# Attention weights split in two parts: the unrounded exponential kept in PSUM instead of SBUF

### Which function is being tuned?

```python
q = (x @ Wq); k = (context @ Wk); v = (context @ Wv)      # 16 heads of 64
sim = jnp.einsum('bhid,bhjd->bhij', q, k) * SCALE         # 8 x 16 x 56 x 1500
attn = jax.nn.softmax(sim, axis=-1)
out = jnp.einsum('bhij,bhjd->bhid', attn, v)
```

### Which lines change?

ACT now writes the rounded exponential to `p_hi` first, and then writes the unrounded exponential over the scores in PSUM, in `sc[t % 2]`. DVE subtracts `p_hi` from `sc` and not from `p_full`; `p_full` is gone. PE's wait before it writes new scores into `sc[t % 2]` was for the exponentials of tile `g-2`, and is now for the subtraction of tile `g-2`. ACT no longer waits for that subtraction.

```diff
-        p_full = [sb(f"p_full{i}", [KP, Q]) for i in range(2)]
...
                     act.wait_ge(scores_ready, g + 1)
-                    wait(act, plo_ready, g - 1)
-                    act.activation(p_full[t % 2][:].rearrange("k (s q) -> k s q", s=2), sc[t % 2][0:KP, :, 0:QH],
+                    wait(act, pv_done, g - 2)
+                    act.activation(p_hi[t % 3][:].rearrange("k (s q) -> k s q", s=2), sc[t % 2][0:KP, :, 0:QH],
                                    ACT.Exp)
                     if (t, 2) in plan and plan[(t, 2)][0] == "transpose":
                         context_hi(b + 1, 1 - par, base + number[(t, 2)], plan[(t, 2)][1])
-                    wait(act, pv_done, g - 2)
-                    act.activation(p_hi[t % 3][:].rearrange("k (s q) -> k s q", s=2), sc[t % 2][0:KP, :, 0:QH],
-                                   ACT.Exp).then_inc(phi_ready, 1)
+                    act.activation(sc[t % 2][0:KP, :, 0:QH], sc[t % 2][0:KP, :, 0:QH], ACT.Exp).then_inc(phi_ready, 1)
...
                 dve.wait_ge(phi_ready, g + 1)
                 wait(dve, pv_done, g - 2)
-                dve.tensor_tensor(p_lo[t % 3][:], p_full[t % 2][:], p_hi[t % 3][:].bitcast(F32),
+                dve.tensor_tensor(p_lo[t % 3][:].rearrange("k (s q) -> k s q", s=2), sc[t % 2][0:KP, :, 0:QH],
+                                  p_hi[t % 3][:].bitcast(F32).rearrange("k (s q) -> k s q", s=2),
                                   ALU.subtract).then_inc(plo_ready, 1)
...
-                    wait(pe, phi_ready, g - 1)
+                    wait(pe, plo_ready, g - 1)
                     scores(g, t, par, 0)
```

### What does the profiler show before the change?

How to read it: one execution, slowest core, us unless ns; L and a number is a source line. 1 busy time by engine, 2 the same in 40 slices (tenths; PEclk the granted TensorE clock), 3 DMA queues, 4 the chain that set the end, 5 groups by cost and what they waited for, 6 DMA issues and landing times.

```text
span 410.6 us, 6309 instructions
## 1 busy us (share of the span) xinstructions
PE 375.9 (92%) x1981; PEld 313.6 (76%) x1981; DVE 300.2 (73%) x462; ACT 226.7 (55%) x315; POOL 86.3 (21%) x95
## 2 busy tenths in 40 slices
PE   4999869898999899999998998999989989999964
PEld 2668748686888688788886886988868878888853
DVE  1787778597789768967898789669977896655422
ACT  1555436663676467635764766357636763577600
POOL 8348240220013120400321204003302040002000
PEclk9999959998999899999999999999989999999995
DMA  7710000100002000200010002000200000001000
GB/s 186 176 50 2 1 0 2 56 2 0 0 3 76 14 2 3 91 0 2 0 66 24 0 0 90 0 0 0 77 13 0 0 34 0 0 2 50 1 2 6
DMA packets 8469, 10.61 MB, mean 26 GB/s; under 512 B 2820, under 2 KB 6460, under 8 KB 8452
## 3 DMA queue, kind: packets, MB, share of 16 engines
q1 hardware_dynamic: 7310, 9.30, 7.7%
q10 hardware_dynamic: 1142, 1.09, 1.0%
HBM read 10.08 MB, written 0.25 MB: 25 GB/s over the span
## 4 chain that ended last, share of the span: by engine, by line
PE 80%; issue 8%; DVE 8%; ACT 2%; DMA 1%; POOL 0%; DVEq 0%; POOLq 0%; SPq 0%
PE sc L1011 31%; PE acc L1011 30%; PE mx L1011 15%; PE mx L1089 2%; DVE max_part L860 2%; DVE x L808 1%; DVE p_lo L877 1%; DMA x_sb<-in_x_dram 1%; ACT ct_hi L609 1%; DVE phi L758 1%; DVE feat_max L748 0%; DMA q_hi<-max_row 0%; ACT p_full L641 0%; DVE merged L792 0%; PE acc L1265 0%
## 5 line engine op out<-in xcount | busy, mean ns | idle before, releaser
L641 ACT ACTIVATE p_full<-sc 125x896 f32<-125x896 f32 x96 | 88.4, 920 | 120.1 <-PE sc L1011 119.9
L877 DVE TENSOR_TENSOR p_lo<-p_full,p_hi 125x896 fp32r<-125x896 f32 x96 | 124.6, 1298 | 18.7 <-ACT p_hi L646 17.5
L860 DVE TENSOR_REDUCE max_part<-mx 128x1 f32<-128x500 f32 x168 | 110.3, 674 | 26.4 <-PE mx L1011 23.9
L646 ACT ACTIVATE p_hi<-sc 125x896 fp32r<-125x896 f32 x96 | 87.5, 912 | 0.0
L1011 PE MATMUL mx<-ct_hi,q_hi 96*128 96x500 f32 x168 | 68.9, 410 | 12.2 <-DVE max_part L860 11.6
L1011 PE MATMUL acc<-p_hi,cn_hi 125*97 125x448 f32 x192 | 73.7, 384 | 0.0
L1011 PE MATMUL sc<-q_hi,ct_hi 97*125 97x448 f32 x192 | 72.9, 380 | 0.3 <-DMA q_hi<-max_row 0.3
L1011 PE MATMUL acc<-p_hi,cn_lo 125*97 125x448 f32 x192 | 71.2, 371 | 0.0
L1011 PE MATMUL acc<-p_lo,cn_hi 125*97 125x448 f32 x192 | 71.1, 371 | 0.0
L1011 PE MATMUL sc<-q_hi,ct_lo 96*125 96x448 f32 x192 | 71.0, 370 | 0.0
L1011 PE MATMUL sc<-q_lo,ct_hi 96*125 96x448 f32 x192 | 70.7, 368 | 0.0
(11 more groups left out here) (197 smaller groups left out, 378.7 us busy)
## 6 DMA issues: line engine op xcount, KB each, us to landing
ctx_nat<-in_ctx_dram SPq DMA_DIRECT2D x8, 562.5 KB
rsum_all<-rsum_dram SPq DMA_DIRECT2D x7, 336.0 KB, 3.0
wq_nat<-in_L_xattn_Wq_dram ACTq DMA_DIRECT2D x1, 512.0 KB, 5.9
wo_nat<-in_L_xattn_Wo_dram SPq DMA_DIRECT2D x1, 512.0 KB, 11.3
wk_nat<-in_L_xattn_Wk_dram ACTq DMA_DIRECT2D x1, 384.0 KB, 8.2
wv_nat<-in_L_xattn_Wv_dram SPq DMA_DIRECT2D x1, 384.0 KB, 9.2
x_sb<-in_x_dram SPq DMA_DIRECT2D x2, 112.0 KB
ffn_int<-in_L_ffn_w_gate_dram SPq DMA_DIRECT2D x1, 192.0 KB, 8.3
```

The lines of the kernel that those rows point to most:

```text
L641: act.activation(p_full[t % 2][:].rearrange("k (s q) -> k s q", s=2), sc[t % 2][0:KP, :, 0:QH], ACT.Exp)
L646: act.activation(p_hi[t % 3][:].rearrange("k (s q) -> k s q", s=2), sc[t % 2][0:KP, :, 0:QH], ACT.Exp).then_inc(phi_ready, 1)
L860: dve.tensor_reduce(max_part[:, j, c:c + 1], mx[at % 2][:, 0:KC], AX.X, ALU.max).then_inc(mx_freed, 1)
L877: dve.tensor_tensor(p_lo[t % 3][:], p_full[t % 2][:], p_hi[t % 3][:].bitcast(F32), ALU.subtract).then_inc(plo_ready, 1)
```

### How long did it take before?

| what | value |
|---|---|
| median of 3 runs | 413.91 us (412.2 to 415.63) |
| profiled execution, its own time | 412.44 us |
| profiled execution, its span | 410.6 us |
| PE busy | 375.9 us (92%) |
| PEld busy | 313.6 us (76%) |
| DVE busy | 300.2 us (73%) |
| ACT busy | 226.7 us (55%) |
| POOL busy | 86.3 us (21%) |
| mean granted clock of PE | 0.962 of full speed |

### What happened to the run time?

Change in run time: -3.6%.

| | before | after |
|---|---|---|
| median | 413.06 us (411.82 to 415.63, 4 runs) | 399.94 us (397.92 to 400.28, 4 runs) |
| ratio, 95% interval | | 0.964 (0.959 to 0.969) |
| span of the profiled execution | 410.6 us | 398.5 us |
| DVE busy | 300.2 us | 279.7 us |
| PE busy | 375.9 us | 371.1 us |

By the medians the kernel became 13.1 us faster, 3.2%; the ratio is 0.964, 3.6% faster.

A forecast was written before the change was run, and what follows sets the result against it. PE was taken to bound the cross-attention, stopping mainly where DVE falls behind. From 413.9 us, 11.6 us of stops came off and 4 us for the moved wait went on, giving 406 us, range 401 to 411.5 us.

The forecast's parts named there:

- the 11.6 us for TensorE's stops: Cross-attention, once in each of seven batches: PE stands still 1.66 us behind a late subtraction; removing these stops saves 11.6 us.
- An operand in PSUM takes the delay away: DVE's subtraction: reading one operand from PSUM, it should take 1.1 to 1.2 us whatever POOL does, not 3.30 us.
- TensorE must now wait for the subtraction of two tiles before: PE before new scores: waits in three to seven batches and a few crowded later steps, 4 us put against the gain.
- At a batch's second tile: Scores at a batch's second step: PE would wait 0.7 us for the subtraction, counted in three to seven batches.
- The order of ScalarE's exponentials does not matter: ACT's two exponentials change their order only, and ACT is not the limit; no time was put on it.
- The way to the other side: Subtraction held off from PSUM too, stops before the scores, 0.7 to 1 us more per batch, about 421 us; slower had 0.08.

### Why was the prediction wrong?

The direction and the mechanism were right; the gain was put too small, at 7.9 us where 13.1 us were measured, and 399.94 us lies just under the range of 401 to 411.5 us. The term that failed is the 11.6 us for TensorE's stops, which was read from idle time alone; in the steps of the trace the stops were worth 18.2 us. A step, here and below, is the time from the first score matmul of one tile to that of the next; there are 95.

The main cause of the gain: with both operands in SBUF, VectorE's subtraction is held off while GpSimd runs an operation on SBUF, and with one operand in PSUM it is not. In the kernel before, the subtraction took up to 3.32 us beside GpSimd's 2.4 us operation, and TensorE stood still behind it; in the changed kernel all 96 take 1.08 to 1.09 us, beside the same operation too, and the kernel takes 399.9 us. With the operand alone put back in SBUF it took 420.3 us; with GpSimd's operations cut short instead, and the operand in SBUF, the kernel before took 397.7 us. The Trainium skill says this on its page "SBUF — State Buffer", section "Who interferes with whom": "A DVE instruction with two SBUF inputs contends with a GpSimd instruction that reads SBUF". The traces agree, with 3.31 us against 1.08 us for the same subtraction.

Point by point:

- An operand in PSUM takes the delay away, and the subtraction takes 1.1 to 1.2 us whatever GpSimd does: right. It was read from two smaller subtractions with a PSUM operand that ran undisturbed inside a GpSimd operation; the new form measured 1.08 us.
- The stops add up to 11.6 us, and that is what goes: this is the step that failed, by size. Steps that had a stop became 18.2 us shorter. The sum in the list of waits counts idle time only. Seven stops cost 1.92 us each from matmul to matmul, 13.4 us; and after three of them TensorE's granted clock fell from 1.0 to 0.5, so that matmuls followed every 0.37 us instead of every 0.20 us, which cost another 1.6 us each, 4.7 us in all. The prediction had the rows of the waits and not the granted clock behind them.
- TensorE must now wait for the subtraction of two tiles before, at a cost of about 4 us: right in total, in part by luck. It was 4.2 us between the kernels before and after when both ran with GpSimd's work cut short, and 1.0 us of that came from a stop that was not foreseen: the first two steps of the first batch have no sums, so the scores of the third tile come early and wait 1.68 us for the first subtraction. Between the traces of the two kernels as they are, the wait cost 5.7 us, since that stop brought the lower clock with it in that execution. At a batch's second tile the step became 0.7 us longer, as forecast, in two batches, and 0.4 us in a third; two late steps in each of three batches, where TensorE also makes the output of a finished pair, cost 0.4 us together.
- The order of ScalarE's exponentials does not matter: right, within about 1.5 us. The 95 steps took 319.3 us both with the moved wait alone and with the moved wait and the new order, the operand being in SBUF in both.
- The way to the other side, that the subtraction is held off from PSUM too, at about 421 us: the condition did not hold. The run with the operand put back in SBUF shows the price of a subtraction that is held off together with the moved wait, 420.3 us. That is near, in part by luck, since it holds two more falls of the clock than the kernel before, about 3 us, which the prediction did not count.

So the sum was 413.9 - 11.6 + 4; measured in the steps it is 18.2 us gained and 5.7 us spent, 12.5 us. The span moved by 12.1 us, since the work ahead of the first step and behind the last together was about 0.3 us longer.

Open is why the clock falls after some stops of about 1.7 us and not after others: in the kernel before it fell after three of seven, and the stop at the start of the first batch cost 1.5 us more in one execution of the changed kernel than in the run of it with GpSimd's work cut short. In the traces of all six kernels it fell, during the batches, behind 14 of 26 stops of 1.6 to 1.7 us, and never without such a stop shortly before. Only one execution of each kernel was traced, so the 4.7 us for three falls belong to that execution.

### What carries over to other kernels?

Where VectorE's two-operand work and GpSimd's work on SBUF overlap, look at the longest duration of the group and not at its mean: 1298 ns on average hid cases of 3.3 us that stopped TensorE. Here leaving one of the operands in PSUM freed the instruction from that delay, and that was worth a longer wait for the PSUM buffer, which cost 4 to 6 us in all. When a stop of TensorE is priced, measure from matmul start to matmul start in the same step of a batch without it, and look at the granted clock in the microseconds behind it.

### What did the runs show of the hardware that was not expected?

- A stop of TensorE of 1.7 us can be followed by a stretch of matmuls at a granted clock of 0.5, which costs nearly as much as the stop: 1.5 to 1.6 us on top of 1.9 us. It followed 14 of 26 such stops in the six traces.
- The subtraction of 125x896 takes 1.081 us with one operand in PSUM and 1.082 us with both in SBUF (medians of 96). Beside no operation of GpSimd, the place of the operand made no difference.
- The delay goes both ways: GpSimd's `q_lo`, its subtraction for the remainder of the queries, took 2.11 us by itself (median) and up to 3.16 us beside a VectorE subtraction with both operands in SBUF; in the changed kernel all eight took 2.06 to 2.12 us.
